# Expert layers of a graph network: activations held in PSUM, and chunks of 512 rows in the first layer

### What does this kernel compute?

```python
# layer 0: buf is [8 experts, 489 rows, 256]
hmid = jax.nn.relu(jnp.einsum('ecd,edf->ecf', buf, w1) + b1[:, None, :])   # 256 -> 1024
ybuf = jnp.einsum('ecf,efd->ecd', hmid, w2) + b2[:, None, :]               # 1024 -> 256
...
# layer 1, for each of the 8 experts; w_dense is zero except at a node's top two
h = jax.nn.gelu(xf @ W1[e] + b1[e], approximate=False)
out = out + w_dense[:, e:e + 1] * (h @ W2[e] + b2[e])
```

### Which lines change?

An activation is written back over its own input in PSUM, and both halves of the split read it there; the SBUF buffers `hid` are gone. The first product runs over three PSUM banks (`HB`) instead of two, and a bank is free again when its split is done. In layer 0 a chunk is all 512 rows of an expert (8 chunks), so a bank holds one feature block (`per_bank` = 1) of 512 rows, the turned rows take two banks, and the second product has four row tiles over two banks. Layer 1 keeps 256 rows. The raw second weights have a single buffer in layer 0. The routing's bounds follow the new chunk size.

```diff
+CH0 = ROW0
+CHUNKS0 = X * ROW0 // CH0
...
 def experts(nc, a, k, layer):
-    nt, pairs = CH // 128, KF // 2
+    rows_of = (CH0, CH)[layer]
+    nt, per_bank = rows_of // 128, 512 // rows_of
+    steps = KF // per_bank
+    HB = 3
...
+        one_raw = rows_of == 512
+        raw = [[k.w_early[:, 0, :], k.w_early[:, 1, :]],
+               [k.w_early[:, 2, :], k.w_early[:, 2, :] if one_raw else sb("w2_raw1", [128, PK])[:, :]]]
-        hid = [sb(f"hidden{q}", [128, 2, CH]) for q in range(2)]
-        pT, pH, pY = ps("p_T"), [ps(f"p_H{i}") for i in range(2)], [ps(f"p_Y{i}") for i in range(nt)]
+        TB = KD * rows_of // 512
+        pT, pH, pY = [ps(f"p_T{i}") for i in range(TB)], [ps(f"p_H{i}") for i in range(HB)], [ps(f"p_Y{i}") for i in range(2)]
...
-                        sp.wait_ge(w_lo[1], 1 + n)
+                        sp.wait_ge(w_lo[1], 1 + n + one_raw)
                         load_w(1, e1, other)
...
-                        for q in range(pairs):
-                            s.wait_ge(up, 1 + n * pairs + q + 1)
-                            s.wait_ge(h_split, 1 + n * pairs + max(q - 1, 0))
-                            for f in range(2):
-                                s.activation(hid[q % 2][:, f, :], pH[q % 2][:, f * CH:(f + 1) * CH], act,
-                                             bias=bias[h][:, 2 * q + f:2 * q + f + 1]).then_inc(acted, 1)
+                        for q in range(steps):
+                            s.wait_ge(up, 1 + n * steps + q + 1)
+                            for f in range(per_bank):
+                                cell = pH[q % HB][:, f * rows_of:(f + 1) * rows_of]
+                                at = per_bank * q + f
+                                s.activation(cell, cell, act, bias=bias[h][:, at:at + 1]).then_inc(acted, 1)
...
-                            v.tensor_copy(h_hi[:, pair, :], hid[q % 2][:, :, :]).then_inc(h_high, 1)
-                            v.wait_ge(h_high, n * pairs + q + 1)
-                            v.tensor_tensor(h_lo[:, pair, :], hid[q % 2][:, :, :], h_hi[:, pair, :].bitcast(F32),
-                                            ALU.subtract).then_inc(h_split, 1)
+                            held = pH[q % HB][:, :].rearrange("p (f n) -> p f n", n=rows_of)
+                            v.wait_ge(acted, 1 + n * KF + per_bank * (q + 1))
+                            v.tensor_copy(h_hi[:, fs, :], held).then_inc(h_high, 1)
+                            v.wait_ge(h_high, n * steps + q + 1)
+                            v.tensor_tensor(h_lo[:, fs, :], held, h_hi[:, fs, :].bitcast(F32), ALU.subtract)\
+                                .then_inc(h_split, 1)
...
                 def first(n, h):
-                    for q in range(pairs):
-                        pe.wait_ge(acted, 1 + n * KF + 2 * max(q - 1, 0))
-                        for f in range(2):
+                    for q in range(steps):
+                        if q < HB:
+                            pe.wait_ge(h_split, 1 + n * steps)
+                        else:
+                            pe.wait_ge(h_split, 1 + n * steps + q - HB + 1)
+                        for f in range(per_bank):
...
                 def second(n, h):
-                    pe.wait_ge(biased, 1 + n * nt)
                     for t in range(nt):
+                        pe.wait_ge(biased, 1 + n * nt + max(t - 1, 0))
```

More of the change, by code:

```diff
@@ L37 @@
 ROW0 = -(-CAP0 // CH) * CH
-CHUNKS0 = X * ROW0 // CH
+CH0 = ROW0
+CHUNKS0 = X * ROW0 // CH0
 NCH = (2 * N + X * (CH - 1)) // CH
@@ L170, in __init__ @@
         self.xj_d = nc.dram_tensor("xj_d", [N, XJW], F32).ap()
-        self.buf = [nc.dram_tensor("rows0_d", [X * ROW0 + CH + N, D], F32).ap(),
+        self.buf = [nc.dram_tensor("rows0_d", [X * ROW0 + CH0 + N, D], F32).ap(),
                     nc.dram_tensor("rows1_d", [NCH * CH + CH, D], F32).ap()]
@@ L295, in _ @@
                 fills = 0
-                for buf, rows in ((k.buf[0], X * ROW0 + CH), (k.buf[1], NCH * CH + CH)):
+                for buf, rows in ((k.buf[0], X * ROW0 + CH0), (k.buf[1], NCH * CH + CH)):
                     for r in range(0, rows, ZR * 128):
@@ L961, in _ @@
                 g.iota(rev_i[:, :, :], pattern=[[0, T], [-1, X]], base=X, channel_multiplier=0).then_inc(iotas, 1)
-                g.iota(node_i[:, :], pattern=[[P, T]], base=X * ROW0 + CH, channel_multiplier=1).then_inc(iotas, 1)
+                g.iota(node_i[:, :], pattern=[[P, T]], base=X * ROW0 + CH0, channel_multiplier=1).then_inc(iotas, 1)
                 g.iota(cix_i[:, :], pattern=[[1, NCH + 2]], base=0, channel_multiplier=0).then_inc(iotas, 1)
@@ L1077, in _ @@
                     ch.mark(v.tensor_copy(k.back[:, 0, :], mx[1][:, :]))
-                    ch.link(v.tensor_scalar(cx[:, :], cix[:, :], float(CH) / ROW0, 0.25 * CH / ROW0 - 0.5, ALU.mult, ALU.add))
+                    ch.link(v.tensor_scalar(cx[:, :], cix[:, :], float(CH0) / ROW0, 0.25 * CH0 / ROW0 - 0.5, ALU.mult, ALU.add))
                     ch.link(v.tensor_scalar(cx[:, :], cx[:, :], ROUND, ROUND, ALU.add, ALU.subtract))
@@ L1129, in ps @@
             return c.enter_context(nc.psum_tensor(f"{name}_e{layer}", [128, 512], F32))
-        raw = [[k.w_early[:, 0, :], k.w_early[:, 1, :]], [k.w_early[:, 2, :], sb("w2_raw1", [128, PK])[:, :]]]
+        one_raw = rows_of == 512
+        raw = [[k.w_early[:, 0, :], k.w_early[:, 1, :]],
+               [k.w_early[:, 2, :], k.w_early[:, 2, :] if one_raw else sb("w2_raw1", [128, PK])[:, :]]]
         hi = [[sb(f"w{p + 1}_hi{h}", [128, PK], F32R) for h in range(2)] for p in range(2)]
@@ L1136, in experts @@
         rows = [sb(f"rows{h}", [128, nt, D]) for h in range(2)]
-        x_hi, x_lo = sb("x_hi", [128, KD, CH], F32R), sb("x_lo", [128, KD, CH], F32R)
-        hid = [sb(f"hidden{q}", [128, 2, CH]) for q in range(2)]
-        h_hi, h_lo = sb("h_hi", [128, KF, CH], F32R), sb("h_lo", [128, KF, CH], F32R)
+        x_hi, x_lo = sb("x_hi", [128, KD, rows_of], F32R), sb("x_lo", [128, KD, rows_of], F32R)
+        h_hi, h_lo = sb("h_hi", [128, KF, rows_of], F32R), sb("h_lo", [128, KF, rows_of], F32R)
         y = [sb(f"out_rows{h}", [128, nt, D]) for h in range(2)]
-        warm = sb("warm", [128, 1])
-        pT, pH, pY = ps("p_T"), [ps(f"p_H{i}") for i in range(2)], [ps(f"p_Y{i}") for i in range(nt)]
+        warm = k.lnt[:, 0, 0:1]
+        TB = KD * rows_of // 512
+        pT, pH, pY = [ps(f"p_T{i}") for i in range(TB)], [ps(f"p_H{i}") for i in range(HB)], [ps(f"p_Y{i}") for i in range(2)]
         w_in = k.w_in
@@ L1152, in load_rows @@
                 def load_rows(n, h):
-                    sp.dma_start(rows[h][:, :, :], buf[bass.ds(n * CH, CH), :].rearrange("(t p) c -> p t c", p=128))\
+                    sp.dma_start(rows[h][:, :, :], buf[bass.ds(n * rows_of, rows_of), :].rearrange("(t p) c -> p t c", p=128))\
                         .then_inc(rows_in[h], 16)
@@ L1193, in store @@
                     s.wait_ge(biased, 1 + (r * 2 + h + 1) * nt)
-                    s.dma_start(ybuf[bass.ds((r * 2 + h) * CH, CH), :].rearrange("(t p) c -> p t c", p=128),
+                    s.dma_start(ybuf[bass.ds((r * 2 + h) * rows_of, rows_of), :].rearrange("(t p) c -> p t c", p=128),
                                 y[h][:, :, :]).then_inc(y_out[h], 16)
-                s.activation(warm[:, :], k.ones[:, 0:1], act)
+                s.activation(warm, k.ones[0:P, 0:1], act)
                 high(0, 0, 1)
@@ L1247, in _ @@
                 one_ahead(v, h_split, biased)
-                both = pT[:, :].rearrange("p (i n) -> p i n", i=KD)
                 def split_x(n):
                     v.wait_ge(turned, 1 + n + 1)
-                    v.tensor_copy(x_hi[:, :, :], both).then_inc(x_high, 1)
-                    v.wait_ge(x_high, n + 1)
-                    v.tensor_tensor(x_lo[:, :, :], both, x_hi[:, :, :].bitcast(F32), ALU.subtract).then_inc(x_split, 1)
+                    for b in range(TB):
+                        half = slice(b * KD // TB, (b + 1) * KD // TB)
+                        both = pT[b][:, :].rearrange("p (i n) -> p i n", n=rows_of)
+                        v.tensor_copy(x_hi[:, half, :], both).then_inc(x_high, 1)
+                        v.wait_ge(x_high, n * TB + b + 1)
+                        v.tensor_tensor(x_lo[:, half, :], both, x_hi[:, half, :].bitcast(F32), ALU.subtract)\
+                            .then_inc(x_split, 1)
                 split_x(0)
@@ L1259, in _ @@
                         n = r * 2 + h
-                        for q in range(pairs):
-                            pair = slice(2 * q, 2 * q + 2)
-                            v.wait_ge(acted, 1 + n * KF + 2 * q + 2)
-                            v.wait_ge(down, 1 + n * nt)
-                            v.tensor_copy(h_hi[:, pair, :], hid[q % 2][:, :, :]).then_inc(h_high, 1)
-                            v.wait_ge(h_high, n * pairs + q + 1)
-                            v.tensor_tensor(h_lo[:, pair, :], hid[q % 2][:, :, :], h_hi[:, pair, :].bitcast(F32),
```

(38 more changed lines are left out.)

### Where does the old version spend its time?

How to read it: one execution, slowest core, us unless ns; L and a number is a source line. 1 busy time by engine, 2 the same in 40 slices (tenths; PEclk the granted TensorE clock), 3 DMA queues, 4 the chain that set the end, 5 groups by cost and what they waited for, 6 DMA issues and landing times. The chain is left out here.

```text
span 2890.0 us, 40909 instructions
## 1 busy us (share of the span) xinstructions
PE 1990.3 (69%) x9952; PEld 1540.8 (53%) x9952; DVE 1639.2 (57%) x3587; ACT 920.0 (32%) x1995; POOL 1739.2 (60%) x1318
## 2 busy tenths in 40 slices
PE   0777776877777698298829866776666048888860
PEld 0566653444434387288717744444445048888860
DVE  7765553555555523266666656666665136666652
ACT  0222220000000034144433355555553034555430
POOL 0588883777777600666541277777772566666656
PEclk9977786677787797599959978888896579999985
DMA  7000002333333500455410033333332345555544
GB/s 296 13 2 2 2 2 92 105 104 105 105 105 105 92 0 0 161 191 193 161 44 19 24 103 108 108 108 108 109 108 31 106 153 197 203 195 191 191 139 118
DMA packets 129054, 303.34 MB, mean 105 GB/s; under 512 B 39469, under 2 KB 79104, under 8 KB 115845
## 3 DMA queue, kind: packets, MB, share of 16 engines
q0 software_dynamic: 65536, 130.82, 17.7%
q1 hardware_dynamic: 43840, 152.01, 14.7%
q10 hardware_dynamic: 19650, 20.21, 2.1%
HBM read 256.29 MB, written 46.27 MB: 105 GB/s over the span
## 5 line engine op out<-in xcount | busy, mean ns | idle before, releaser
L804 PE MATMUL p_part<-edge_rows,one_hot 128*125 128x256 f32 x1664 | 627.2, 493 | 300.0 <-DVE one_hot L692 123.8
L804 PEld LDWEIGHTS p_part<-edge_rows,one_hot 128*125 128x125 f32 x1664 | 324.8, 229 | 564.7 <-DVE one_hot L692 208.7
L636 POOL DMA_INDIRECT edge_rows<-xn_d,gather_idx x416 | 393.6, 946 | 164.6 <-issue 123.6
L636 POOL DMA_INDIRECT edge_rows<-xj_d,gather_idx x416 | 394.3, 948 | 136.5 <-issue 118.5
L1228 POOL TENSOR_TENSOR w_lo_e<-w_raw_early,w_hi_e 128x2048 fp32r<-128x2048 f32 x72 | 331.4, 4620 | 122.7 <-ACT w_hi_e L1190 122.7
L342 POOL DMA_INDIRECT edges_d<-scatter_rec,scatter_idx x200 | 288.9, 1445 | 147.4 <-issue 138.3
L1264 DVE CAST h_hi_e<-hidden_e 128x512 fp32r<-128x512 f32 x192 | 232.7, 1212 | 107.5 <-ACT hidden_e L1211 107.5
L739 DVE TENSOR_TENSOR node_sums<-node_sums,p_part 125x256 f32 x416 | 175.1, 421 | 196.2 <-PE p_part L804 193.4
L1281 PE MATMUL p_Y_e<-w_hi_e,h_hi_e 128*128 128x256 f32 x768 | 233.9, 305 | 67.3 <-DVE h_lo_e L1266 53.7
L531 PE MATMUL p_sorted<-hot_tile,hot_row 125*128 125x416 f32 x800 | 226.2, 444 | 76.6 <-ACT hot_tile L368 50.8
L1211 ACT ACTIVATE hidden_e<-p_H_e,bias_e 128x256 f32<-128x256 f32 x384 | 161.2, 471 | 340.8 <-DVE h_lo_e L1266 175.4
(11 more groups left out here) (304 smaller groups left out, 3896.2 us busy)
## 6 DMA issues: line engine op xcount, KB each, us to landing
w_raw_early<-in_f_w SPq DMA_DIRECT2D x78, 1024.0 KB, 5.0
w_raw_e<-in_f_w SPq DMA_DIRECT2D x24, 1024.0 KB, 4.9
rows_e<-rows_d SPq DMA_DIRECT2D x50, 256.0 KB, 2.7
rows_d<-zero_rows SPq DMA_DIRECT2D x24, 512.0 KB, 9.8
y_d<-out_rows_e ACTq DMA_DIRECT2D x48, 256.0 KB, 3.1
edge_rows<-xn_d,gather_idx POOLq DMA_INDIRECT x416, 2.7
edge_rows<-xj_d,gather_idx POOLq DMA_INDIRECT x416, 2.8
bias_e<-in_f_b SPq DMA_DIRECT2D x50, 132.0 KB, 2.3
```

The costliest lines, as they stand in the source:

```text
L636: g.indirect_dma_start(out=rows[:, s, :], out_offset=None, in_=table, in_offset=bass.IndirectOffsetOnAxis(ap=idx[:, s // QT, s % QT:s % QT ...
L804: nc.tensor.matmul(part[s % 4][0:P, 0:D], hot[:, s, :], rows[:, s, 0:D], start=True, stop=True).then_inc(summed, 1)
```

### How long did it take before?

| what | value |
|---|---|
| time, median of 3 runs (lowest to highest) | 2890.81 us (2888.51 to 2893.5) |
| profiled execution: span | 2890.0 us |
| TensorE matmuls (PE) busy | 1990.3 us (69%) |
| TensorE weight loads (PEld) busy | 1540.8 us (53%) |
| VectorE (DVE) busy | 1639.2 us (57%) |
| ScalarE (ACT) busy | 920.0 us (32%) |
| GpSimd (POOL) busy | 1739.2 us (60%) |
| mean granted TensorE clock | 0.827 of full |

### What was expected?

PE was to bound both expert stages once the split's stall behind POOL was gone: 69 us less in layer 1 and 45 in layer 0, together 114 off 2890.8, giving 2777 us, range 2762 to 2802.

### What happened to the run time?

The kernel now needs 3.9% less time.

The changed kernel takes 2778.6 us (median of 4 runs, 2769.8 to 2779.5) against 2890.4 us (4 runs, 2888.5 to 2893.5) before: the ratio is 0.9605, with a 95% interval of 0.9591 to 0.962. The profiled executions span 2776.5 and 2890.0 us. The forecast was 2777 us.

What follows compares the result with a forecast made beforehand.

Steps and rivals of the forecast that it cites:

- The main cause: Both expert stages: a chunk's first cast, SBUF to SBUF, takes 3.80 us, ending with POOL's weight split; reading PSUM avoids this.
- The dearer cast: Activation split: a cast from PSUM takes 0.69 us against 0.42 unhindered, so a pair's split costs 1.4 us.
- Three banks hide ScalarE and VectorE: First product: three PSUM banks hide ACT's and DVE's work behind PE, a pair's split costing as much as 12 matmuls.
- Layer 1: Second expert stage, 32 chunks: falls from 450 us to 381, 11.9 us a chunk, 69 less.
- The turning: PE's time in a 256-row chunk: 11.3 us for matmuls, about 11.8 with the turning; 1 us in a 512-row chunk.
- Layer 0: First expert stage: eight 512-row chunks of 23.3 us take 186 us, 45 less than 231.
- The larger chunk: Layer 0's 512-row chunk keeps the columns of two; POOL and DMA halve there, off the path.
- The way to a slower kernel: In-place PSUM accesses much dearer or colliding with PE: 3 us for each of 192 split steps, about 3035 us; slower 0.02.

### Why was the prediction right?

**The main cause.** The kernel became 112 us faster because VectorE's split of the activations no longer waits for GpSimd's split of the weights. In the kernel before, in 44 of the 48 chunks of the two stages, the first cast of the activations, from SBUF to SBUF, took 3.7 to 4.0 us, where the median cast took 0.42 us. Every one of the 44 ended 0.27 to 0.29 us after a GpSimd instruction of 4.6 us, and ScalarE and TensorE waited behind it. (In each stage's first chunk a subtraction was held instead; in its last, no cast.) The profile page of the kernel before has 232.7 us for the 192 casts; at 0.423 each they would be 81 us, so 151 us were waiting, part of it hidden behind TensorE's work. In a chunk of layer 1 that is not the first, the gap before the second product fell from 1.8 to 0.4 us, and the second product, which before waited for one split after another, from 6.6 to 5.6 us. Two runs show that the wait is the cause. With GpSimd's instructions in the loop cut to an eighth of their columns, and the buffers as before, the kernel took 2789.8 us; one extra full-size GpSimd instruction (4.5 us) ahead of each loop made the two stages start some 7.5 us later in all. The longest cast was 0.56 us. With the split read from PSUM and the GpSimd work at its full amount (256-row chunks in both layers), it took 2774.9 us, and no cast was longer than 0.694 us. Both take the same obstacle away, one by shortening what is waited for and one by ending the wait, and both bring layer 1 from 451 us to 375 or less.

The kernel before shows the same by itself. Once the last weights of a stage are split, GpSimd has no instruction left, and the last chunk runs beside none (timeline of POOL, PE and DVE at the end of layer 1):

```profile
2783.91 4.62 POOL L1228 TENSOR_TENSOR w_lo_e<-w_raw_e,w_hi_e 128x2048 fp32r<-128x2048 f32 x1 [4.88 <-ACT w_hi_e L1190]
2786.80 0.28 PE L1281 MATMUL p_H_e<-x_hi_e,w_hi_e 128*128 128x256 f32 x1
...
2789.41 0.43 DVE L1264 CAST h_hi_e<-hidden_e 128x512 fp32r<-128x512 f32 x1 [1.98 <-ACT hidden_e L1211]
...
2798.04 0.28 PE L1283 MATMUL p_Y_e<-w_hi_e,h_lo_e 128*128 128x256 f32 x1
```

GpSimd's last instruction ends at 2788.53, the first cast begins 0.9 us later and takes 0.43 us, and the chunk takes 11.24 us from its first matmul to its last, where the chunks before it, but for the stage's first, took 14.0 to 14.3 us from first matmul to first matmul.

The Trainium skill, page "SBUF — State Buffer", section "Who interferes with whom", says that VectorE and GpSimd share one pair of SBUF ports, held for a whole instruction, and that copies and casts can take it in a two-port mode. The waits that end with GpSimd's instruction agree with it. It says too that a VectorE instruction with two SBUF inputs is held up by a GpSimd instruction that reads SBUF. The kernel before shows one case (timeline of DVE and POOL at the start of layer 0):

```profile
1207.40 13.80 POOL L1228 TENSOR_TENSOR w_lo_e<-w_raw_early,w_hi_e 128x2048 fp32r<-128x2048 f32 x3 [7.17 <-ACT w_hi_e L1190]
...
1216.77 4.97 DVE L1266 TENSOR_TENSOR h_lo_e<-hidden_e,h_hi_e 128x512 fp32r<-128x512 f32 x1
```

The subtraction, 0.69 us elsewhere, ended 0.54 us after POOL's three instructions (1221.20). With one of the two inputs in PSUM none of 192 took over 0.694 us.

**The dearer cast.** The prediction took the price of a cast out of PSUM, 0.69 us, from the cast of the turned rows (x), which already read PSUM. That makes four splits of 1.4 us a chunk, each hidden behind 12 matmuls of TensorE. It held: a median of 0.692 us, and TensorE was busy 373.9 of 375 us in layer 1.

**Three banks hide ScalarE and VectorE.** Right, and worth more than the prediction told. A bank is now held through product, activation and split, where it was free after the activation. With two banks instead of three the changed kernel took 2844.3 us, 66 us longer: without the third bank the move to PSUM would have kept only 46 us of its gain. Depth alone is not the cause either: with three SBUF buffers and three banks but the split in SBUF, the kernel took 2855.3 us, 36 us less than before, and the first cast still took 3.1 us.

**Layer 1.** Predicted 11.9 us a chunk, 381 us, 69 less; measured 374.3 us, 11.7 a chunk, 77 less. The term that was too large is TensorE's own time. Matmuls of 256 columns were taken at 0.118 us, read from one chunk, but in both kernels some chunks have 0.113 us and others 0.116 to 0.118 (before, 13 of layer 1's first products had 0.113 us; after, 15). The turning was taken at 0.5 us a chunk and costs 0.36. From the second chunk on, a chunk takes 11.5 to 11.7 us, 11.6 on average. The first takes 14.0 us, for which the sum had no term: at each stage's start TensorE, idle before it, is granted half the clock (windows of the kernel after, columns as above):

```profile
2313.00:2315.00 2.00, 2.00 (x11) 2.00 (x11) 0.00 (x0) 0.79 (x2) 2.00 (x1) 0.50 0.95 398
...
2317.00:2319.00 2.00, 2.00 (x19) 2.00 (x18) 1.58 (x3) 1.16 (x3) 2.00 (x1) 1.00 0.98 279
```

Until 2315.9 its matmuls follow one another every 0.213 us, which costs this chunk some 2.2 us. The stage of the kernel before begins in the same way.

**Layer 0.** Predicted 186 us, 45 less; measured 186.0 us, but only 39.9 less. The term that was too large is the time before: it was taken as 231 us from a window that ran 5 us past the end of the stage, whose last instruction ended at 1438.1 us, so that the stage had taken 225.9. The first chunk also begins 2.8 us later, and its first matmul waits for the split of the turned rows, now 512. That the 186 us came out to the tenth is luck: a chunk was priced at 23.3 us (its terms, 11.3 + 11.3 + 1 less 0.2, give 23.4) and takes 22.7 to 23.2, but the first, with the half clock at its start, takes 25.4 us. The errors of the two layers, some 8 us each, cancel as well (37.1 us with the later start against 45, and 77.0 against 69), which is why 114 us were forecast and 113.5 us lie between the spans. The mechanism was right and each layer's gain was right to 8 us; the agreement to half a microsecond is chance.

**The larger chunk.** The prediction held the halved GpSimd and DMA work of layer 0 to be off the path. With layer 0 back at 256 rows the kernel took 2774.9 us against 2778.6, intervals of the ratios overlapping: once the split does not wait for GpSimd, half the weight work is worth nothing measurable. TensorE processes the same columns either way. Whether a 512-row chunk would help while the split is still done in SBUF was not tried.

**The way to a slower kernel.** The prediction named one: in-place PSUM writes by ScalarE and reads by VectorE so dear that each of the 192 split steps takes 3 us. It did not come: both halves of a split together take 1.4 us, and activations of 256 columns in place have a median of 0.446 us, against 0.472 into SBUF.

### What carries over to other kernels?

When a short VectorE instruction is now and then as long as what is left of a GpSimd instruction, compare its end with GpSimd's: moving one operand to PSUM makes each cast dearer (0.42 to 0.69 us here; the subtraction stayed at 0.69) and can still win if it ends the waiting. A buffer that is held for one stage of work more may need one more copy: here the third bank was worth 66 us. Bound a stage by its first and last instruction, not by a round window, before a saving is worked out from it.

### What did the runs show of the hardware beyond what was expected?

- The wait seems to work in both directions, though lightly: with three SBUF buffers, GpSimd instructions that started while VectorE was in a subtraction with both inputs in SBUF took 4.85 to 4.88 us, and the others 4.60 to 4.66; in the kernel after their median is 4.64 us. No run isolates this.
- ScalarE writing its activation back over PSUM is no slower than writing it to SBUF: 0.446 us against 0.472 us for 256 columns, and 0.66 us for 512.
- A first-product matmul of 512 columns starts 0.228 us after the one before it (1286.52, 1286.75, 1286.98 us in layer 0 of the kernel after), twice the 0.113 to 0.118 us of one of 256 columns: halving the number of matmuls and weight loads at the same number of columns gained TensorE next to nothing.
- Each expert stage begins at the lower clock, 1.2 GHz (0.50 granted), and gets 2.4 GHz about 5 us later (2315.9 and 1220.3 us in the kernel after, whose stages begin at 2311.2 and 1215.0). From there TensorE kept it (1.00 granted), busy over 99% of the time by modelled ends.
